# Block schedule reordered, eight weight rotations and the LayerNorm moved and split, in an eight-core Mamba-2 and FFN layer

## Chip, cores and metric

One Trainium2 chip, eight cores, each with its own 256 of the 2048 tokens. The time is device microseconds of the slowest core. In the text PE is TensorE, DVE is VectorE, ACT is ScalarE, POOL is GpSimd and SP is the queue that issues most transfers.

## What is computed

The reference, cut to its steps (L 2048 tokens, 512 wide; 64 heads of 16; state 128; FFN 2048):

```
x  = u + out_proj(rmsnorm(scan(silu(conv4(in_proj(layernorm(u)))))*silu(z)))
     dt = softplus(dt_raw + bias); decays are exp of running sums of dt*A
x  = x + ffn(layernorm(x)):
     h = fwht(x*SU_ug)/64;  h = silu(h @ Wg.T * sg*64) * (h @ Wu.T * su*64)
     y = (fwht(h*SU_dp)/64) @ Wd.T * sd*64
```

The Walsh-Hadamard transform of the 2048 hidden channels is done half on the activations (128 by 128) and half on W_down: the sixteen row tiles of W_down are multiplied by a tile_hadamard matrix, written to a scratch tensor in DRAM (rotated_dram), and read back later as dn_w_raw. One such product is called a rotation here.

## The kernel before

Every core scans all 2048 tokens of its own prefix: its own 256 in chunks of 64 with outputs, the 1792 before them only for the state that they leave. There is no exchange between cores. All matmuls that need full accuracy are made of a high and a low part (fp32r), three matmuls each.

The first phase (scan_phase) runs as follows. The own tokens are projected (project_own, eleven tiles), z is projected (project_z), and then come four blocks of earlier tokens, b = 0 to 3, of 512, 512, 512 and 256 tokens. In a block PE makes ten projections, project(b, i), of twelve matmuls; i = 0 gives dt, the others B and x. Each engine executes an order that is written out by hand; PE, ACT, DVE and POOL meet only through semaphores. What surrounds project(b, i):

- dt_rows(b) (L1347) after i = 2 transposes dt. take_dt, start_dt and finish_dt on DVE (L1006 to L1032) make softplus from it, and finish_dt ends with d_a (L1031).
- decay_sums(b) (L1354) multiplies d_a with triangles of ones, two and eight matmuls in a block of 512. It stands after project(b, AFTER_SUM[b]), and AFTER_SUM is (8, 7, 7, 8). It takes a turn of the two banks pj. ACT then takes its exponential (L864), and weights_to_end (L1034) follows on DVE.
- rows(b-1, s) (L1365) transposes x and B of the block before, weigh on DVE scales them (L1051), add_rows (L1394) adds them to the state one projection later. The slots are ROWS_AT.
- transpose_norm(b+2, k) (L1250) transposes the normalized input of the block after next, high_part on ACT and low_part on DVE split it. The slots are NORM_AT. norm(g) (L942) is the statistics, root(g) on POOL the inverse root, apply(g, i) on ACT (L672) the scaling.
- rotate(b, i) (L1270) is one rotation, in t_ps; ACT takes the result (L718), SP stores it. All sixteen stand in blocks 1 to 3, at ROT_AT.
- conv(b, pair) on DVE (L976) is the causal convolution, silu on ACT (L728) its activation. evacuate(b, i) on ACT (L710, L711) empties a bank.
- own_scan(i) in block 0 is the scan of the own tokens, with front, difference, from_state, state_sum and diagonal on PE. scale_off (L1093) and own_state (L1111) on DVE serve it.
- high_out and low_out split w_out in block 3.

After block 3 come rows(3, 0) and rows(3, 1), the last state and the output of the prefix state. rows(3, 0) uses the banks pj, so it waits for the exponentials of the sums.

The second phase (out_phase) starts when all engines have ended the first. out_tile(t) (L1892) makes eight tiles of the output projection for both halves i of the own 256 tokens. n_ps gets the mean square, POOL makes its root (L1721), DVE adds the residual (L1836), takes statistics (L1840, L1843), POOL makes the root (L1726) and DVE applies it for both halves (L1847). PE transposes (L1916), makes the input transform (L1928, L1929) and then sixteen rounds of gate_up(e), transform(e-1) and down(e-2). SP loads six pairs of gate and up tiles at the start, then three tiles of dn_w_raw. ACT's queue holds high_down(0), which waits for the first of those, ahead of the first silu of the FFN.

Of the kernel before, what the change touches and what calls it, by code (L numbers as in the profile page):

```python
# [16 lines left out]
ALU = mybir.AluOpType  # L17
# [46 lines left out]
AFTER_DT, AFTER_SUM = 2, (8, 7, 7, 8)  # L64
# [25 lines left out]
assert len(ROT_SLOTS) == NI  # L90
# [25 lines left out]
def build(nc, a, out, csd, csg, rotd):  # L116
    with ExitStack() as outer:
# [14 lines left out]
        had32 = sb("had32", [P, P])  # L132
        fv_in = outer.enter_context(nc.semaphore("ffn_vectors_in"))
        scan_phase(nc, a, ident, x1, y, z, spare, w_hi, w_lo, xt_hi, xt_lo, fv, had32, fv_in, csd, csg, rotd)
# [13 lines left out]
        out_phase(nc, a, ident, x1, y, z, spare, w_hi, w_lo, xt_hi, xt_lo, fv, had32, gu_raw, dn_raw, gu_in, dn_in,  # L148
                  load_gu, load_dn, out)
# [7 lines left out]
def scan_phase(nc, a, ident, x1, y, z, spare, w_hi, w_lo, xt_hi, xt_lo, fv, had32, fv_in, csd, csg, rotd):  # L157

    with ExitStack() as ctx:
# [85 lines left out]
        tile_had = sb("tile_hadamard", [P, P])  # L245
# [47 lines left out]
        csp_step, csp_ready, cs_written = sem("csp_step"), sem("csp_ready"), sem("cs_written")  # L293
# [35 lines left out]
        def xt_bank(g, k):  # L329

            return (t_ps, x_ps[:, 0:512], x_ps[:, 512:DI], s_ps)[k] if g < 2 else s_ps if g == 2 or g == 3 and k < 3 else t_ps
# [38 lines left out]
        def _(sp):  # L370
# [30 lines left out]
            sp.wait_ge(csp_ready, 1)  # L401
# [46 lines left out]
            for n in range(NI):  # L448
                store_rot(n)
                if 1 <= n and n + RRING - 1 < NI:  # L450
                    load_rot(n + RRING - 1)
                if n == 9:
                    sp.wait_ge(xnt_ps, KD * (NBK + 1))
                    ov = a["w_out"].rearrange("(t p) d -> p t d", p=P)
                    for i in range(2):
                        sp.dma_start(o_raw[:, i * 4:(i + 1) * 4], ov[:, i * 4:(i + 1) * 4]).then_inc(o_in, 16)
            sp.wait_ge(fv_in, 16)
            for i in range(RRING):
                sp.wait_ge(w_in[RRING + i], 16 * (1 + NI // RRING))

        @block.gpsimd
        def _(pool):
# [45 lines left out]
            def own_decays():  # L508
# [16 lines left out]
                nc.gpsimd.tensor_tensor(csp[:, 2, :], work[3][lo, :], csp[:, 1, :], ALU.subtract).then_inc(csp_ready, 1)  # L525
                pool.wait_ge(csp_ready, 1)
# [86 lines left out]
            for b in range(NBK):  # L613
                if b == 1:
                    last_times_cb(3)
                for i in range(NB):
# [27 lines left out]
                    if b == 1 and i == 7:  # L644
                        root(4)
                    if b == 2 and i % 2 == 1:
                        gate(i // 2)
                    if b == NBK - 1 and i < TI:
# [1421 lines left out]
```

## Time and profile before

| | |
|---|---|
| median of the two runs | 401.13 us (401.03 to 401.24) |
| the profiled execution, its own time | 400.95 us |
| its span, slowest core (7) | 399.1 us, the other seven 391.5 to 397.8 us |
| busy: PE, DVE, ACT, POOL | 335.1, 262.6, 205.5, 145.2 us |
| mean granted clock of PE, core 7 | 0.946 |

The profiled execution is 1.85 us longer than its span. Busy time is a union for each engine. The granted clock is a share of 2.4 GHz, so 0.5 is 1.2 GHz. In a trace row the time in square brackets is how long the engine sat idle ahead of the instruction, and behind the arrow stands what released it.

### The profile page before, as it was taken

What the parts mean: (1) busy time and instruction counts of PE and PEld (TensorE: products, weight loads), DVE (VectorE), ACT (ScalarE), POOL (GpSimd) and SP (SyncE); (2) the same over time, 40 slices, a digit from 0 to 9 for tenths busy, and PEclk for the clock granted to TensorE, in tenths of its full rate; (3) what the DMA queues carried; (4) which work ended last, traced back from release to release, by engine and by line L of the source; (5) the groups of instructions that cost most, each with busy time, mean ns of one, the idle gap of its engine ahead of it and who ended that gap; (6) DMA issues with size and microseconds to landing.
All of it is one profiled execution on the core that took longest, in us unless ns stands there. A gap on an engine that the chain in (4) does not pass through costs nothing. (4 is left out here: it accounts for less than half of the span.)

```text
span 399.1 us, 5835 instructions; the slowest of 8 cores (391.5 to 399.1 us)
## 1 busy us (share of the span) xinstructions
PE 335.1 (84%) x2044; PEld 271.8 (68%) x2044; DVE 262.6 (66%) x449; ACT 205.5 (51%) x384; POOL 145.2 (36%) x180
## 2 busy tenths in 40 slices
PE   0647897999969969999998989977494699999994
PEld 0646785687747847785775767655373689999993
DVE  2379983598897866886669776695664537344424
ACT  1347449973613963457642585373052256566631
POOL 3457540445550311031343226231203147655540
PEclk9989899999989999999999999985979599999998
DMA  7997102000002310312211281000086126643201
GB/s 161 292 308 154 54 24 59 6 3 5 4 2 73 140 29 26 105 54 90 69 53 54 72 322 55 28 26 0 0 212 237 53 80 195 202 159 118 68 0 53
DMA packets 22788, 36.38 MB, mean 91 GB/s; under 512 B 4840, under 2 KB 6120, under 8 KB 22760
## 3 DMA queue, kind: packets, MB, share of 16 engines
q1 hardware_dynamic: 20888, 34.68, 27.7%
q0 software_dynamic: 1872, 1.34, 2.3%
q8 instruction: 16, 0.26, 0.3%
q14 instruction: 12, 0.10, 0.1%
HBM read 31.89 MB, written 4.92 MB: 92 GB/s over the span
## 5 line engine op out<-in xcount | busy, mean ns | idle before, releaser
L1293 PE MATMUL pj<-xt_hi,w_hi 128*128 128x512 f32 (+4 forms) x204 | 83.0, 407 | 13.0 <-DVE dt_work L1125 5.1
L1295 PE MATMUL pj<-xt_hi,w_lo 128*128 128x512 f32 (+4 forms) x204 | 72.9, 357 | 0.0
L1294 PE MATMUL pj<-xt_lo,w_hi 128*128 128x512 f32 (+4 forms) x204 | 72.8, 357 | 0.0
L1293 PEld LDWEIGHTS pj<-xt_hi,w_hi 128*128 128x128 f32 (+1 forms) x204 | 40.1, 196 | 24.2 <-issue 14.9
L976 DVE SCALAR_TENSOR_TENSOR even_blocks<-raw,scan_vectors,even_blocks 128x256 f32<-128x256 f32 (+1 forms) x84 | 50.9, 669 | 1.0 <-ACT even_blocks L711 0.5
L1294 PEld LDWEIGHTS pj<-xt_lo,w_hi 128*128 128x128 f32 (+1 forms) x204 | 40.2, 197 | 8.7 <-issue 4.2
L1295 PEld LDWEIGHTS pj<-xt_hi,w_lo 128*128 128x128 f32 (+1 forms) x204 | 39.9, 195 | 5.8
L710 ACT ACTIVATE raw<-pj 128x512 f32<-128x512 f32 (+1 forms) x36 | 19.6, 544 | 42.8 <-PE pj L1295 42.8
L976 DVE SCALAR_TENSOR_TENSOR odd_blocks<-raw,scan_vectors,odd_blocks 128x512 f32<-128x512 f32 x54 | 40.9, 817 | 0.4 <-ACT odd_blocks L711 0.2
L1941 PE MATMUL gu_ps<-xt_hi,gu_w_hi 128*128 128x256 f32 x128 | 36.3, 283 | 0.9 <-DVE xt_lo L1865 0.9
L1943 PE MATMUL gu_ps<-xt_hi,gu_w_lo 128*128 128x256 f32 x128 | 36.2, 283 | 0.0
L1942 PE MATMUL gu_ps<-xt_lo,gu_w_hi 128*128 128x256 f32 x128 | 36.2, 283 | 0.0
L506 POOL COPY halo<-raw 128x3 f32<-128x3 f32 x27 | 7.7, 286 | 73.5 <-ACT odd_blocks L711 40.6
L1707 POOL TENSOR_TENSOR gu_w_lo<-gu_w_raw,gu_w_hi 128x512 fp32r<-128x512 f32 x16 | 21.3, 1332 | 33.9 <-ACT gu_w_hi L1742 33.8
L1405 PE MATMUL st_ps<-x_weighted,b_rows 128*128 128x512 f32 x56 | 27.5, 617 | 4.4 <-issue 3.3
L1051 DVE TENSOR_TENSOR x_weighted<-x_ps,decay_to_end 128x1024 f32<-128x1024 f32 x13 | 15.9, 1224 | 19.5 <-PE x_ps L1391 19.4
L1874 DVE SCALAR_TENSOR_TENSOR z<-gu_ps,ffn_vectors,z 128x256 f32<-128x256 f32 x16 | 7.7, 484 | 30.2 <-ACT z L1788 30.2
L1941 PEld LDWEIGHTS gu_ps<-xt_hi,gu_w_hi 128*128 128x128 f32 x128 | 24.5, 191 | 1.7 <-DVE xt_lo L1865 1.1
L1942 PEld LDWEIGHTS gu_ps<-xt_lo,gu_w_hi 128*128 128x128 f32 x128 | 24.5, 191 | 0.5
L1943 PEld LDWEIGHTS gu_ps<-xt_hi,gu_w_lo 128*128 128x128 f32 x128 | 24.5, 191 | 0.0
L500 POOL COPY raw<-halo 128x3 f32<-128x3 f32 x36 | 14.4, 404 | 24.5 <-DVE odd_blocks L976 13.1
L1713 POOL TENSOR_TENSOR w_lo<-dn_w_raw,w_hi 128x512 fp32r<-128x512 f32 x16 | 21.2, 1326 | 4.6 <-ACT w_hi L1751 4.6
(254 smaller groups left out, 778.0 us busy)
## 6 DMA issues: line engine op xcount, KB each, us to landing
rotated<-in_w_down SPq DMA_DIRECT2D x16, 256.0 KB, 3.0
rotated_dram<-rotated SPq DMA_DIRECT2D x16, 256.0 KB, 2.0
gu_w_raw<-in_w_gate SPq DMA_DIRECT2D x16, 256.0 KB, 3.5
gu_w_raw<-in_w_up SPq DMA_DIRECT2D x16, 256.0 KB, 3.8
dn_w_raw<-rotated_dram SPq DMA_DIRECT2D x16, 256.0 KB, 2.7
u_tiles<-in_u SPq DMA_DIRECT2D x3, 1024.0 KB, 12.8
odd_blocks<-in_w_in SPq DMA_DIRECT2D x10, 256.0 KB, 10.7
u_tiles<-in_w_out SPq DMA_DIRECT2D x2, 1024.0 KB, 7.8
```

Source lines behind the costliest of these rows:

```text
L710: nc.scalar.activation(raw[:, ci % NSL, HALO:HALO + size], src[:, 0:size], ACT.Copy)
L976: ins = nc.vector.scalar_tensor_tensor(acc, raw[:, ci % NSL, k:k + size], cw[:, t, k:k + 1], acc, ALU.mult, ALU.add)
L1051: nc.vector.tensor_tensor(heads(xw[n % 2]), heads(src[:]), ew[b % 2][:, 1 + s, :].unsqueeze(2).broadcast_to([P, NH, HD]), ALU.mult).then_i ...
L1293: nc.tensor.matmul(dst, hi_w[:, k, 0:m], hi[:, k], start=(k == 0), stop=False)
L1294: nc.tensor.matmul(dst, hi_w[:, k, 0:m], lo[:, k], start=False, stop=False)
L1295: ins = nc.tensor.matmul(dst, lo_w[:, k, 0:m], hi[:, k], start=False, stop=(k == KD - 1))
L1405: ins = nc.tensor.matmul(st_mem[:, h * 512:(h + 1) * 512], b_rows[n % 2][:], xw[n % 2][:, h * 512:(h + 1) * 512], start=(s == 0), stop=(s ...
L1707: nc.gpsimd.tensor_tensor(wgu_lo[:, r, 1], gu_raw[:, e % GU_RAW, 1], r32(wgu_hi[:, r, 1]), ALU.subtract).then_inc(u_lo, 1)
L1713: nc.gpsimd.tensor_tensor(wd_lo[:, n % DRING], dn_raw[:, n % DN_RAW], r32(wd_hi[:, n % DRING]), ALU.subtract)\
L1941: nc.tensor.matmul(dst, wgu_hi[:, r, half, k, :], xh_hi[:, k, :], start=(k == 0), stop=False)
L1942: nc.tensor.matmul(dst, wgu_hi[:, r, half, k, :], xh_lo[:, k, :], start=False, stop=False)
L1943: ins = nc.tensor.matmul(dst, wgu_lo[:, r, half, k, :], xh_hi[:, k, :], start=False, stop=(k == KD - 1))
```

## The change

- AFTER_SUM becomes (9, 9, 9, 9): decay_sums follows the last projection of every block, on PE, and its exponential (now exp_sums) stands behind the last evacuation of the block, on ACT.
- Eight rotations stay in blocks 1 to 3 (two, three, three). The other eight W_down tiles are loaded into the odd_blocks memory in block 3, once rows(2, 3) has read it. PE rotates them in the second phase (late_rotate) between the end of the output projection and the input transform, ACT takes them (take_late), SP stores them, and only then loads dn_w_raw.
- The last four output-projection tiles go by halves of the tokens: four tiles for half 0, then four for half 1. DVE does residual, statistics and scaling of half 0 and then of half 1, PE transposes by halves. POOL starts splitting the FFN weights only after both halves have been scaled.
- In block 1 the first transpose of the next input goes from slot 3 to 4, ACT's apply(3, t) goes behind copy_b and in two pairs, and apply(4, t) goes to block 2. In block 2 the transposes go to slots 3, 5, 7 and 8. norm(4) goes from slot 7 to 9.
- finish_dt(0) goes behind own_state(2), finish_dt(1) and (2) from slot 6 to 7, weights_to_end(0) behind the last product with C and B. norm(1) goes behind the two operations that take the own dt. The late half of silu(b-1) goes ahead of the first evacuation in blocks 2 and 3.
- high_out and low_out go one slot later, so that high_out(7) follows the last evacuation.

```diff
-AFTER_DT, AFTER_SUM = 2, (8, 7, 7, 8)
+AFTER_DT, AFTER_SUM = 2, (9, 9, 9, 9)
-ROT_AT = {1: (4, 5, 6, 7, 9), 2: (0, 1, 3, 5, 7, 9), 3: (0, 1, 3, 5, 7)}
+EARLY = 8
+LATE = NI - EARLY
+ROT_AT = {1: (5, 9), 2: (1, 4, 9), 3: (1, 3, 5)}
-NORM_AT = {(1, 3): 0, (1, 5): 1, (1, 7): 2, (1, 8): 3} | {(2, 2 * k + 2): k for k in range(4)}
+NORM_AT = {(1, 4): 0, (1, 5): 1, (1, 7): 2, (1, 8): 3, (2, 3): 0, (2, 5): 1, (2, 7): 2, (2, 8): 3}
...
 SP, scan phase
+            sp.wait_ge(x_rows, SI0[NBK - 1])
+            for n in range(LATE):
+                sp.dma_start(spare[:, n, :], wd[:, EARLY + n, :]).then_inc(late_in, 16)
...
 ACT, scan phase
                 take_rotated(b, 0)
+                if b >= 2:
+                    silu(b - 1, SPLIT + 1, NR - 1)
...
-                    if b == 1 and i == 2:
-                        for t in range(4):
-                            apply(3, t)
...
+                if AFTER_SUM[b] == NB:
+                    exp_sums(b)
...
 DVE, scan phase
-            norm(1)
             v, w1, w2, w3, w4 = (t[:] for t in work)
             dve.wait_ge(proj_ps, 1)
             nc.vector.tensor_scalar(v, pj[0][:, CONV:OC], dtb[:, 0:1], None, ALU.add).then_inc(dt_taken, 1)
             dve.wait_ge(dt_taken, 1)
             nc.vector.scalar_tensor_tensor(w1, v, -1.0, v, ALU.mult, ALU.max).then_inc(o_nabs, 1)
+            norm(1)
...
             first_times_cb(2, 1)
-            finish_dt(0)
             first_times_cb(2, 2)
             low_part(2, 3)
             scale_off(2)
             own_state(2)
+            finish_dt(0)
             conv(0, 3)
...
 SP, out phase
+            sp.wait_ge(late_in, 16 * LATE)
+            for n in range(LATE):
+                sp.wait_ge(late_done, n + 1)
+                sp.dma_start(ro[:, EARLY + n, :], spare[:, n, :]).then_inc(stored, 16)
+            sp.wait_ge(stored, 16 * LATE)
             for n in range(DN_RAW):
                 load_dn(sp, n)
...
 POOL, out phase
+            for i in range(OT):
+                pool.wait_ge(root_step, i + 1)
+                nc.gpsimd.tensor_tensor(rs[:, i:i + 1], ve[:, i:i + 1], neg_half[:, i:i + 1], ALU.pow).then_inc(rs_ready, 1)
+            pool.wait_ge(xn_done, OT)
...
 ACT, out phase
+            for n in range(FIRST):
+                take_late(n)
             for k in range(KD):
                 act.wait_ge(xnt_ps, k // 2 + 1)
...
+            for n in range(FIRST, LATE):
+                take_late(n)
...
 DVE, out phase
+            norm(0)
+            apply(0)
+            norm(1)
+            apply(1)
...
 PE, out phase (FIRST = 5)
+            def late_rotate(n):
+                if n >= 2:
+                    pe.wait_ge(late_done, n - 1)
+                nc.tensor.matmul(late_bank(n)[:], tile_had[:], spare[:, n, :], start=True, stop=True).then_inc(late_ps, 1)
+
+            pe.wait_ge(late_in, 16 * LATE)
+            late_rotate(0)
+            transpose_half(0)
+            for n in range(1, FIRST):
+                late_rotate(n)
+            transpose_half(1)
+            for n in range(FIRST, LATE):
+                late_rotate(n)
```

## Rows read from the trace of the kernel before

**Rows 1.** Busy time by stage, slowest core: us, then each engine, PE clock, DMA.

```profile
64.25:126.12 61.87, 56.49 (x469) 43.46 (x469) 47.59 (x65) 35.89 (x63) 25.37 (x31) 0.97 0.02 3
126.12:181.94 55.82, 52.52 (x305) 38.69 (x303) 43.59 (x75) 33.25 (x48) 11.19 (x26) 0.97 0.24 76
181.94:230.65 48.71, 46.95 (x209) 33.46 (x207) 34.91 (x52) 26.03 (x42) 13.56 (x23) 1.00 0.24 78
...
303.84:321.48 17.64, 7.87 (x41) 7.16 (x41) 10.33 (x18) 4.46 (x12) 3.58 (x4) 0.71 0.18 64
```

**Rows 2.** Waits of PE over the span: total us, times, longest.

```profile
PE pj L1360 <- DVE d_a L1031: 7.7, 3, 3.7
PE f_xt_ps L1916 <- DVE y L1847: 6.9, 1, 6.9
PE pj L1293 <- DVE dt_work L1125: 5.1, 1, 5.1
```

**Rows 3.** Timeline, DVE, own phase: the operation behind norm(1), and start_softplus.

```profile
24.49 0.45 DVE L1125 TENSOR_SCALAR dt_work<-pj,scan_vectors 128x256 f32<-128x256 f32 x1
...
25.89 0.29 DVE L1001 TENSOR_SCALAR dt_work<-dt_work 128x256 f32<-128x256 f32 x1 [0.49 <-ACT dt_work L819]
```

**Rows 4.** Timeline, PE, decay sums of block 0 and block 1.

```profile
117.02 1.44 PE L1360 MATMUL pj<-d_a,later 128*128 128x320 f32 x2 [3.66 <-DVE d_a L1031]
118.25 2.39 PE L1362 MATMUL pj<-d_a,ones 128*128 128x256 f32 x8
...
170.75 1.31 PE L1362 MATMUL pj<-d_a,ones 128*128 128x256 f32 x8
```

**Rows 5.** Timeline, block 1: ACT's apply(3, t), PE's add_rows, DVE's finish_dt and conv.

```profile
141.24 2.93 ACT L672 ACTIVATE u_tiles<-u_tiles,minus_mean_rstd,rstd 128x512 f32<-128x512 f32 x4 [2.09 <-POOL minus_mean_rstd L486]
...
146.45 2.47 PE L1405 MATMUL st_ps<-x_weighted,b_rows 128*128 128x512 f32 x4 [3.30 <-issue]
...
165.79 0.28 DVE L993 TENSOR_SCALAR dt_work<-dt_work 128x256 f32<-128x256 f32 x1
...
169.53 4.05 DVE L976 SCALAR_TENSOR_TENSOR even_blocks<-raw,scan_vectors,even_blocks 128x512 f32<-128x512 f32 x6
```

**Rows 6.** Timeline, PE: one rotation.

```profile
260.73 1.02 PE L1287 MATMUL t_ps<-rotated,tile_hadamard 128*128 128x512 f32 x2
```

**Rows 7.** Timeline, end of block 3.

```profile
266.15 5.09 DVE L976 SCALAR_TENSOR_TENSOR even_blocks<-raw,scan_vectors,even_blocks 128x256 f32<-128x256 f32 x9
...
269.70 1.28 ACT L728 ACT_TABLE_LOAD   x1
271.00 1.36 ACT L728 ACTIVATE even_blocks<-even_blocks 128x1024 f32<-128x1024 f32 x2
272.41 0.47 PE L1389 MATMUL s_ps<-ident,even_blocks 128*128 128x128 f32 x1 [3.60 <-ACT even_blocks L728]
```

**Rows 8.** Timeline, LayerNorm of the second phase, POOL and DVE.

```profile
303.84 1.41 DVE L1836 SCALAR_TENSOR_TENSOR x<-dn_ps,gate_rs,x 128x512 f32<-128x512 f32 x2 [4.58 <-PE dn_ps L1900]
...
307.75 2.66 POOL L1707 TENSOR_TENSOR gu_w_lo<-gu_w_raw,gu_w_hi 128x512 fp32r<-128x512 f32 x2
307.81 2.88 DVE L1847 TENSOR_SCALAR y<-x,f_mv,f_rs 128x512 f32<-128x512 f32 x2 [1.15 <-POOL f_rs L1726]
```

**Rows 9.** Groups by line, DVE: the same kind and size of operation at the start.

```profile
L957 DVE TENSOR_SCALAR u_tiles<-u_tiles,mean_var,rstd 128x512 f32<-128x512 f32 x3 | 1.5, 542 | 0.0
```

**Rows 10.** Chain of work that ended last, input transform: start, us, what.

```profile
315.41 0.21 PE hr_ps L1928
...
318.70 0.12 PE hr_ps L1928
```

**Rows 11.** DMA issues: count, KB each, median us to landing.

```profile
rotated_dram<-rotated SPq DMA_DIRECT2D x16, 256.0 KB, 2.0
dn_w_raw<-rotated_dram SPq DMA_DIRECT2D x16, 256.0 KB, 2.7
...
even_blocks<-in_w_z SPq DMA_DIRECT2D x1, 1024.0 KB, 15.0
```

More of the change, by code:

```diff
@@ L925, in _ @@
                         full_parts()
-                    if b == NBK - 1 and i <= TI:
-                        high_out(i - 1)
+                    if b == 1 and i in (2, 3):
+                        apply(3, 2 * i - 4)
+                        apply(3, 2 * i - 3)
+                    if b == NBK - 1 and i >= 2:
+                        high_out(i - 2)
                     if b == NBK - 1 and i == 7:
@@ L1213, in _ @@
                         low_part(b + 2, NORM_AT[b, i])
-                    if b < NBK - 1 and i == 6:
-                        finish_dt(b)
                     if b == NBK - 1 and i % 2 == 0:
@@ L1226, in _ @@
                         start_dt(b)
-                    if i == 7 and b == 1:
-                        norm(4)
                     if i == 9:
+                        if b == 1:
+                            norm(4)
                         conv(b, 4)
@@ L1249, in _, with norm_slot @@
         def _(pe):
+            def norm_slot(g, k):
+                return next(slot for slot in NORM_AT if slot[0] == g - 2 and NORM_AT[slot] == k)
             def transpose_norm(g, k):
@@ L1278, in rotate @@
                     pe.wait_ge(rot_done, n)
-                if b == 1 and i == 9:
-                    pe.wait_ge(xt_lo_done, KD * 4)
-                if b == 2:
-                    pe.wait_ge(xt_lo_done, KD * 4 + min(i // 2, KD))
+                pe.wait_ge(xt_lo_done, KD * 3 + sum(slot <= (b, i) for slot in NORM_AT))
                 if b == NBK - 1:
-                    pe.wait_ge(xt_lo_done, KD * 5)
                     if i >= 2:
@@ L1766, in _, with take_late @@
             high_weights(1)
+            def take_late(n):
+                act.wait_ge(late_ps, n + 1)
+                nc.scalar.activation(spare[:, n, :], late_bank(n)[:], ACT.Copy).then_inc(late_done, 1)
+            for n in range(FIRST):
+                take_late(n)
             for k in range(KD):
@@ L1915, in _, with transpose_half @@
+                hi, lo = yg_hi[:, t % YR, tok], yg_lo[:, t % YR, tok]
+                nc.tensor.matmul(o_ps[i][:], hi, wo_hi, start=(t == 0), stop=False)
+                nc.tensor.matmul(o_ps[i][:], hi, wo_lo, start=False, stop=False)
+                return nc.tensor.matmul(o_ps[i][:], lo, wo_hi, start=False, stop=(t == TI - 1))
+            def transpose_half(i):
+                pe.wait_ge(xn_done, i + 1)
+                for k in range(KD):
                     c0 = k % 2 * OWN + i * P
                     ins = nc.tensor.transpose(xt_ps[k // 2][:, c0:c0 + P], xn[:, i, k * P:(k + 1) * P], ident[:])
-                if k % 2:
-                    ins.then_inc(xnt_ps, 1)
+                    if i == OT - 1 and k % 2:
+                        ins.then_inc(xnt_ps, 1)
@@ new lines, in _ @@
+            for t in range(TI - YR):
+                for i in range(OT):
+                    ins = out_half(t, i)
+                ins.then_inc(out_done, 1)
+            for i in range(OT):
+                for t in range(TI - YR, TI):
+                    if i == 0 and t == TI - 1:
+                        pe.wait_ge(ones_set, 2)
+                        pe.wait_ge(sq_summed, TI)
+                        for h in range(OT):
+                            ins = nc.tensor.matmul(n_ps[:, h:h + 1], sqa[:, h * P:(h + 1) * P], ones[:], start=True, stop=True)
+                        ins.then_inc(norm_ps, 1)
+                    ins = out_half(t, i)
+                ins.then_inc(out_done, 1)
```

146 lines of the change are left out of this document (66 added, 80 removed).

## The prediction

> **What bounds the kernel now.** I read the share of each engine by stage first, then who waits for whom on PE, then the timeline around each long wait. The reader is to see in the stages that PE is busy 52.5 of 55.8 us in block 1 and 47.0 of 48.7 in block 2, with DVE at 43.6 and 34.9 [rows 1]. So in the blocks PE's own work and its few waits are the time. In the stage of the second LayerNorm and input transform PE is busy 7.9 of 17.6 us, at a granted clock of 0.71 [rows 1]. There a chain through DVE, POOL and ACT sets the time. The list of PE's waits names what the change touches: 7.7 us in three waits for d_a, 6.9 us for the normalized x, 5.1 us for DVE to take dt at the start [rows 2]. The FFN rounds that follow aren't touched.
>
> **The change part by part.** The sum is made against the profiled execution, 400.95 us.
>
> *Own phase.* PE's 5.1 us wait ends with L1125, which stands behind norm(1) and its input's transfer. Moved ahead, that wait is gone, but PE then runs into POOL's weight splits, whose order still has root(1) in it. What reaches further is DVE: from L1125 to the start of softplus 1.40 us pass [rows 3] that will now lie ahead of norm(1), and the convolutions behind them set when the banks come free. Value 1.4 us. Bounds: 0, if POOL stays last, and 5.1, the whole wait.
>
> *Block 0.* The sums of block 0 wait 3.66 us and then run at half clock: 1.44 and 2.39 us for the two groups, against 1.31 for the second in block 1 [rows 4]. At that ratio the ten matmuls shrink from about 3.4 to about 1.7 us (estimate from these rows). The new order puts project(0, 9), the diagonal and front(3), some 6 us of PE, ahead of them, and on DVE the scale_off and own_state that were behind finish_dt. finish_dt takes 3.7 us, from 165.79 to 169.53 in block 1 [rows 5]. By the timeline it would begin when own_state has POOL's product, and end within about 0.4 us of PE's arrival. Gain 3.66 + 1.7 - 0.4 = 4.9 us. Bounds: 2.0, if finish_dt is pulled long by POOL again, and 5.3.
>
> *Rotations.* One takes 1.02 us as a pair with about 0.1 of it overlapped [rows 6], so 0.9 of PE's time. Blocks 1, 2 and 3 lose three, three and two.
>
> *Block 1.* Gone: three rotations, 2.7 us; add_rows' wait of 3.30 us behind 2.93 us of apply(3, t), which ACT now does behind copy_b [rows 5]; and the low clock after it. This add_rows takes 2.47 us; I put the whole loss of clock there, with the transposes and part of a projection, at 1.8 us (estimate from the ratio in rows 4). The new table loads are off the path: ACT is idle over a third of the block [rows 1]. New waits: DVE has less slack once PE is faster. Followed, with conv at 4.05 us a pair and finish_dt at 3.7 [rows 5], diagonal(3) waits about 2.1 us for scale_off behind norm(3), rows(0, 2) about 0.5 for low_part, and rows(0, 3) about 2.0 for low_part(3, 2), which now stands behind finish_dt(1). Gain 2.7 + 3.3 + 1.8 - 4.6 = 3.2 us. The sums cost the same in their new place. Bounds: 0 (waits take all) and 7.8 (none).
>
> *Block 2.* Three rotations, 2.7, and 1.8 of the waits for d_a: 7.7 us in all [rows 2] less block 0's 3.66 leave 4.0, by the timeline 1.8 here and 2.3 in block 3. finish_dt(2) ahead of low_part costs transpose_norm(4, 3) about 1.1. Gain 3.4 us. Bounds 0 and 4.5.
>
> *Block 3 and its end.* One rotation before the last rows(2, s), 0.9. But silu(2) ahead of the first evacuation, with its table load of 1.28 us [rows 7], makes dt_rows wait about 0.8, since projections of 256 columns are short. At the end the last sums' wait (some 2.3 us of the 7.7) goes and the last projection ends some 3 us sooner. DVE isn't faster: its nine convolutions run from 266.15 to 271.24 without a gap [rows 7], and silu and rows(3, 0) follow them. Behind the last evacuation ACT now has high_out(7), a load, the exponential and the load for silu, about 3.5 us, which just fits in that cover; rows(3, 0) comes at 271.6 instead of 272.41 [rows 7]. Gain 0.9 - 0.8 + 0.8 = 0.9 us. Without the cover, ACT's extra 2.2 us stand on the path: bounds -2.2 and 3.1. The loads of eight tiles by SP in block 3 come behind its w_out loads and are due 40 us later; they cost nothing.
>
> The Trainium skill, ScalarE: Activation LUTs, What ACT_TABLE_LOAD costs, gives about 1.28 us for the load and a drain of 1.38 more for each switch of set. The trace has the load at 269.70 and the silu at 271.00 [rows 7], so 1.28 and no drain. By the page the last chain would be 2.8 us longer, block 3's first wait 1.4.
>
> *Second phase.* Half 0 of the output projection ends 12 matmuls sooner, but its root is later: the mean square's matmuls now have fifteen others of 0.23 us behind them, 3.5 us, and ACT and POOL need 1.3 of that, so DVE starts 2.2 us ahead of its old 303.84 [rows 8], at about 301.65 (estimate from the timeline, on the old clock). Residual and statistics took 1.41 us for two halves and about the same again; the scaling took 2.88 for two, beside POOL's first splits of 2.66 [rows 8]; the same operation took 0.54 alone [rows 9]. With POOL held back, a half is 0.7 + 0.65 + 0.3 + 0.7 + 0.54, some 3.0 us, and two end at 307.7 instead of 310.7. PE meanwhile rotates; transpose_half(1) stands behind five rotations (5 x 0.9 and a transpose from 303.8: 308.9), so half of these 3 us is lost again. The last rotation waits for ACT's take_late(5) behind its four copies, and the input transform starts at about 313.0 instead of 314.65. It gains again by its clock: 17 of its 32 matmuls ran at 0.21 us a piece, the later ones at 0.12 [rows 10], after PE had been idle 6.9 us [rows 2]. PE is no longer idle that long; 17 x 0.09 = 1.5, with the shorter hand-offs 1.9. Gain 1.7 + 1.9 = 3.6 us. Bounds: 1.6 (clock stays low) and 5.4.
>
> The Trainium skill, SBUF — State Buffer, Who interferes with whom, says that a DVE operation of this kind and a GpSimd operation hold one pair of ports for a whole instruction, and the second one blocks. By that rule the trace agrees with 1.44 against 0.54 us.
>
> *Store and reload.* The eighth rotation is taken at about 313.8. Store 2.0 and load 2.7 us [rows 11], with issue times, put the first dn_w_raw at about 319.7. ACT needs it ahead of the first silu at about 321.1. Cover 1.4 us; cost nothing, and beyond the cover it costs one for one.
>
> *Sum.* 1.4 + 4.9 + 3.2 + 3.4 + 0.9 + 3.6 = 17.4 us. 400.95 - 17.4 = 383.55; the median lies 0.18 above the profiled run, so **383.7 us**.
>
> **The rivals.** *A: DVE's queue takes the blocks' gain.* The waits that I put at 4.6 and 1.1 us grow until blocks 1 and 2 gain nothing. For it: DVE is at 78% of block 1 [rows 1], and each of its steps is moved closer to a PE that comes sooner. Against: 72% in block 2, and waits of DVE for PE there. 383.7 + 6.6 = 390.3 us.
>
> *B: the late rotations aren't hidden.* If all eight lie on the path to the transform, 7.2 us, against 3.0 for the LayerNorm and 1.5 for the clock: the phase loses 2.7 instead of gaining 3.6, 390.0 us. For it: PE's order has five of them ahead of the second transposes. Against: PE idles 6.9 us there in one wait [rows 2], and two of the rotations stand ahead of any normalized half.
>
> *C, the other side: the round trip through DRAM.* The slowest landing in the rows is 15.0 us [rows 11]. If store and load each take that, the first dn_w_raw lands at 343.8, 22.7 us late, and ACT stands before its first silu: 406.4 us, slower than before. It decides from a round trip of 6 us on, and makes the kernel slower from about 24 us. Against: that landing was in the crowded start; here 0.18 of the DMA time is used [rows 1].
>
> *D: a drain with each table switch.* As a mechanism here: ACT's queue 1.4 us longer at two switches in each of blocks 1 and 2, at block 3's first evacuation and at the end, all on the path: up to 6 x 1.4 = 8.4, 392.1 us. The skill's page on ScalarE above states such a drain.
>
> *E: the change doesn't do what it says*, as the sums' waits return behind the last projection because finish_dt is later too: 7.7 us back, 391.4 us. That can happen where finish_dt(b) stands one slot later, but a projection and an add_rows, 4.5 us, now lie between.
>
> **How the numbers follow.** Forecast 0.68; A 0.12, B 0.07, C 0.04, D 0.03, E 0.06. The six terms' bounds give half-widths of 2.6, 1.7, 3.9, 2.3, 2.7 and 1.9 us; as independent errors 6.3. Range **376.5 to 391.5 us**, a little wider than that, to take in A, B and E. A measurement of this kernel can tell about 2%, 8.0 us, from no change; faster by more means below 393.1. Two of A, B, D, E together, or C in part, end between: **faster 0.88, same 0.10, slower 0.02**.
>
> **What would show it.** PE's three waits for d_a are gone or below 1 us. add_rows in block 1 has no wait of 3.3. PE waits for low_part or scale_off in block 1, about 4 us in all. From the start of one dt projection to the next: about 57, 52.6, 45.3 us. The scaling in the second phase takes about 0.55 us. The input transform runs at full clock throughout. ACT's high_down(0) doesn't wait long for its transfer. The prediction is wrong if new waits of PE in the blocks pass 10 us, if rows(3, 0) follows the exponential by more than the convolutions, or if the first FFN silu waits.

## The result and the profile after

The changed kernel takes 396.86 us in the median of 11 executions (394.93 to 416.62), the kernel before 401.94 us in 10 on the same chips (399.69 to 409.33). The ratio is 0.986, with a 95% interval of 0.983 to 0.989. So it is faster by 1.4%. By the 2% bound that the prediction set itself this counts as "same", where "faster" had a chance of 0.88. The forecast was 383.7 us, range 376.5 to 391.5: the direction was right, the size was not, and the time lies outside the range. In some executions of every kernel the cores of one die show a lower granted clock and the time is some per cent longer, so ratios leave these out, stages in the experiments are medians of the cores without it, and where a median below lies far above its lowest time, the lowest is the one to read.

The profiled execution took 396.07 us; its slowest core is core 3, with a span of 394.3 us. First the same stages as in [rows 1] and the waits of PE, as in [rows 2]. The second block 0 line is that of core 5.

```profile
61.38:120.17 58.79, 56.48 (x468) 42.93 (x469) 42.73 (x62) 36.53 (x64) 25.27 (x30) 0.97 0.10 27
120.17:179.77 59.60, 51.61 (x299) 38.67 (x298) 47.09 (x80) 31.95 (x44) 11.70 (x26) 0.94 0.09 31
179.77:229.13 49.36, 46.30 (x202) 33.42 (x201) 37.77 (x54) 27.23 (x40) 16.05 (x29) 0.97 0.22 72
300.50:316.58 16.08, 14.60 (x66) 8.97 (x64) 9.12 (x20) 8.97 (x20) 3.98 (x4) 1.00 0.43 155
```

```profile
60.74:117.94 57.20, 54.93 (x469) 42.24 (x469) 42.73 (x62) 36.54 (x64) 25.53 (x30) 1.00 0.09 25
```

```profile
PE pj L1370 <- DVE d_a L1044: 4.3, 2, 3.8
PE t_ps L1297 <- DVE xt_lo L974: 4.2, 1, 4.2
...
PE s_ps L1399 <- ACT even_blocks L734: 3.4, 1, 3.4
PE t_ps L1281 <- DVE xt_lo L974: 3.0, 1, 3.0
PE t_ps L1500 <- issue: 2.4, 2, 1.8
...
PE s_ps L1399 <- DVE xt_lo L974: 2.0, 1, 2.0
```

Against the slowest core of before, stage by stage, each from the start of one marked matmul to the next:

| stage | before | after | gain | forecast |
|---|---|---|---|---|
| up to block 0 | 64.25 | 61.38 | 2.9 | 1.4 |
| block 0 | 61.87 | 58.79 | 3.1 | 4.9 |
| block 1 | 55.82 | 59.60 | -3.8 | 3.2 |
| block 2 | 48.71 | 49.36 | -0.65 | 3.4 |
| block 3 up to rows(3, 0) | 41.76 | 41.77 | 0.0 | 0.9 |
| rows(3, 0) to the first gate_up | 49.07 | 45.68 | 3.4 | 3.6 |
| the rest, and what lies outside the span | 79.47 | 79.49 | 0.0 | 0 |

The sum is 4.9 us, the whole difference of the two profiled executions. Of the 12.5 us that are missing against the forecast, 7.0 lie in block 1 and 4.0 in block 2. In the list of waits the 3.3 us of add_rows and the 6.9 us of the second LayerNorm are gone, as forecast. In their place stand waits for DVE's low parts (xt_lo), 9.2 us in three, and one wait of 3.8 us for d_a, where the longest of before was 3.7. The 5.1 us wait for dt in the own phase is gone too, but waits there for ACT to empty a bank (L695) grew from 2.2 us to 5.2 us in four.

**Block 1.** The timelines of DVE and PE around the longest of them:

```profile
146.20 4.06 DVE L989 SCALAR_TENSOR_TENSOR even_blocks<-raw,scan_vectors,even_blocks 128x512 f32<-128x512 f32 x6
...
150.50 1.75 DVE L1015 RECIPROCAL dt_work<-dt_work 128x256 f32<-128x256 f32 x1
...
153.20 0.69 DVE L974 TENSOR_TENSOR xt_lo<-s_ps,xt_hi 128x512 fp32r<-128x512 f32 x1
```

```profile
154.04 2.04 PE L1297 MATMUL t_ps<-rotated,tile_hadamard 128*128 128x512 f32 x2 [4.25 <-DVE xt_lo L974]
155.09 1.42 PE L1303 MATMUL pj<-xt_hi,w_hi 128*128 128x512 f32 x1
...
157.14 0.39 PE L1303 MATMUL pj<-xt_hi,w_hi 128*128 128x512 f32 x1
```

PE stands before rotate(1, 5). The low part that releases it reads s_ps, another bank than the rotation's t_ps. It isn't needed for the rotation: the new wait in rotate (L1293; e1 below shows the line) counts all low parts with a slot `<= (b, i)`, so that of its own slot too. On DVE that one stands behind a pair of convolutions (4.06 us) and the operations of start_dt. Behind the wait the rotation takes 2.04 us instead of 1.02 [rows 6], and the projection's first matmuls are slow until 157.14: the granted clock is 0.51 in these 3.1 us. rows(0, 3) later waits 1.96 us, where the forecast had 2.0, and the diagonal 1.79, where it had 2.1 (the profile names no releaser, L1500; DVE's scale_off, behind norm(3), ends just ahead of it). rows(0, 2), put at 0.5, doesn't wait, as PE has stood before it.

**Block 2.** DVE and POOL ahead of PE's wait in transpose_norm(4, 3), and that wait:

```profile
200.75 6.29 DVE L989 SCALAR_TENSOR_TENSOR odd_blocks<-raw,scan_vectors,odd_blocks 128x512 f32<-128x512 f32 x6
...
218.83 1.37 DVE L1044 TENSOR_TENSOR d_a<-dt_work,scan_vectors 128x256 f32<-128x256 f32 x1
220.12 0.41 DVE L974 TENSOR_TENSOR xt_lo<-t_ps,xt_hi 128x256 fp32r<-128x256 f32 x1
```

```profile
200.21 1.94 POOL L598 TENSOR_TENSOR state<-state,decay_to_end 128x1024 f32<-128x1024 f32 x1
202.11 1.73 POOL L607 TENSOR_TENSOR y<-y,z 128x512 f32<-128x512 f32 x1
...
218.46 1.46 POOL L607 TENSOR_TENSOR y<-y,z 128x512 f32<-128x512 f32 x1
```

```profile
220.59 0.44 PE L1281 MATMUL t_ps<-ident,u_tiles 128*128 128x128 f32 x2 [2.99 <-DVE xt_lo L974]
```

DVE has no pause from 199.61 to here. Six convolutions take 6.29 us instead of 4.05 [rows 5], and the last operation of finish_dt 1.37 instead of 0.42 us, each while POOL runs a tensor operation. That is 3.2 us more than the undisturbed times, about the wait. Most of it isn't new. The six convolutions in the same place of the kernel before:

```profile
204.82 5.95 DVE L976 SCALAR_TENSOR_TENSOR odd_blocks<-raw,scan_vectors,odd_blocks 128x512 f32<-128x512 f32 x6
```

So 1.9 us of the 3.2 stood in the trace of before already; there finish_dt came behind the low part of its slot, not ahead of it.

**End of block 3.** PE, then DVE, POOL and ACT:

```profile
266.04 0.76 PE L1370 MATMUL pj<-d_a,later 128*128 128x192 f32 x2 [3.76 <-DVE d_a L1044]
...
270.90 0.47 PE L1399 MATMUL s_ps<-ident,even_blocks 128*128 128x128 f32 x1 [3.35 <-ACT even_blocks L734]
```

```profile
260.44 2.07 DVE L1008 SCALAR_TENSOR_TENSOR dt_work<-dt_work 128x128 f32<-128x128 f32 x3
...
262.87 1.17 DVE L1010 TENSOR_SCALAR dt_work<-dt_work 128x128 f32<-128x128 f32 x1
264.08 1.25 DVE L1011 SCALAR_TENSOR_TENSOR dt_work<-dt_work 128x128 f32<-128x128 f32 x1
...
266.50 3.89 DVE L989 SCALAR_TENSOR_TENSOR even_blocks<-raw,scan_vectors,even_blocks 128x256 f32<-128x256 f32 x9
```

```profile
260.42 1.29 POOL L612 TENSOR_TENSOR w_lo<-u_tiles,w_hi 128x512 fp32r<-128x512 f32 x1
262.55 2.63 POOL L612 TENSOR_TENSOR w_lo<-u_tiles,w_hi 128x512 fp32r<-128x512 f32 x2 [0.84 <-ACT w_hi L811]
```

```profile
267.93 1.28 ACT L734 ACT_TABLE_LOAD   x1
269.22 1.62 ACT L734 ACTIVATE even_blocks<-even_blocks 128x1024 f32<-128x1024 f32 x2
```

The sums come behind the last projection, PE comes sooner, and DVE doesn't: finish_dt(3) ends at 265.98, so PE waits longer than before. POOL's splits of w_out, one slot later now, fall beside finish_dt(3), which ends 36.9 us into the block instead of 35.0, and no longer beside the nine convolutions, which take 3.89 us instead of 5.09 [rows 7]. rows(3, 0) starts 41.77 us into the block where it was 41.76.

**Second phase.** DVE's two scalings, PE's rotations and the start of the input transform:

```profile
303.05 0.55 DVE L1876 TENSOR_SCALAR y<-x,f_mv,f_rs 128x512 f32<-128x512 f32 x1 [0.67 <-POOL f_rs L1745]
...
306.05 0.55 DVE L1876 TENSOR_SCALAR y<-x,f_mv,f_rs 128x512 f32<-128x512 f32 x1 [0.66 <-POOL f_rs L1745]
```

```profile
304.15 3.70 PE L1962 MATMUL gu_ps<-odd_blocks,tile_hadamard 128*128 128x512 f32 x8
307.68 0.60 PE L1939 MATMUL f_xt_ps<-ident,y 128*128 128x128 f32 x4
...
311.05 0.67 PE L1981 MATMUL hr_ps<-xt_hi,had 128*128 128x256 f32 x1
311.56 0.28 PE L1982 MATMUL hr_ps<-xt_lo,had 128*128 128x256 f32 x1
```

Each half takes DVE 3.0 us, the scaling 0.55 where it was 1.44. The second transposes stand behind the five rotations, and the transform runs at full clock from its second matmul on, as forecast. Counted from rows(3, 0), DVE starts 1.8 us sooner than in [rows 7, 8], where 2.2 were forecast. ACT takes the first dn_w_raw at 317.21 without a wait.

### The profile page after: what moved, and what is told of

Its sections match the earlier page's. It is cut to its first block and busy times, and to the rows that moved or that the text cites. A ratio compares the mean times of both kernels' runs of the same rounds, so it can differ in the third digit from the quotient of the medians.

```text
span 394.3 us, 5838 instructions; the slowest of 8 cores (388.7 to 394.3 us)
## 1 busy us (share of the span) xinstructions
PE 335.2 (85%) x2044; PEld 268.7 (68%) x2044; DVE 261.8 (66%) x451; ACT 210.9 (54%) x388; POOL 144.2 (37%) x180
## 5 line engine op out<-in xcount | busy, mean ns | idle before, releaser
L1303 PE MATMUL pj<-xt_hi,w_hi 128*128 128x512 f32 (+4 forms) x204 | 81.5, 400 | 12.1 <-ACT even_blocks L695 5.2
L989 DVE SCALAR_TENSOR_TENSOR even_blocks<-raw,scan_vectors,even_blocks 128x256 f32<-128x256 f32 (+1 forms) x84 | 50.6, 667 | 0.2
L1304 PEld LDWEIGHTS pj<-xt_lo,w_hi 128*128 128x128 f32 (+1 forms) x204 | 39.3, 193 | 8.1 <-issue 3.7
L1305 PEld LDWEIGHTS pj<-xt_hi,w_lo 128*128 128x128 f32 (+1 forms) x204 | 39.2, 192 | 6.2 <-issue 0.6
L1415 PE MATMUL st_ps<-x_weighted,b_rows 128*128 128x512 f32 x56 | 27.4, 616 | 1.2 <-DVE x_weighted L1064 1.0
L506 POOL COPY raw<-halo 128x3 f32<-128x3 f32 x36 | 15.7, 439 | 22.4 <-DVE odd_blocks L989 15.6
L1733 POOL TENSOR_TENSOR w_lo<-dn_w_raw,w_hi 128x512 fp32r<-128x512 f32 x16 | 21.3, 1329 | 4.6 <-ACT w_hi L1771 4.6
## 6 DMA issues: line engine op xcount, KB each, us to landing
odd_blocks<-in_w_in SPq DMA_DIRECT2D x10, 256.0 KB, 12.5
```

Of the source, the lines that this page charges most:

```text
L989: ins = nc.vector.scalar_tensor_tensor(acc, raw[:, ci % NSL, k:k + size], cw[:, t, k:k + 1], acc, ALU.mult, ALU.add)
L1303: nc.tensor.matmul(dst, hi_w[:, k, 0:m], hi[:, k], start=(k == 0), stop=False)
L1304: nc.tensor.matmul(dst, hi_w[:, k, 0:m], lo[:, k], start=False, stop=False)
L1305: ins = nc.tensor.matmul(dst, lo_w[:, k, 0:m], hi[:, k], start=False, stop=(k == KD - 1))
L1415: ins = nc.tensor.matmul(st_mem[:, h * 512:(h + 1) * 512], b_rows[n % 2][:], xw[n % 2][:, h * 512:(h + 1) * 512], start=(s == 0), stop=(s ...
L1733: nc.gpsimd.tensor_tensor(wd_lo[:, n % DRING], dn_raw[:, n % DN_RAW], r32(wd_hi[:, n % DRING]), ALU.subtract)\
```

## The experiments

The comparisons are made on stages. A ratio stands where there were executions enough to form one.

| run | us, median (lowest) | ratio to before, 95% | block 1 | block 2 | block 3 to rows(3, 0) |
|---|---|---|---|---|---|
| changed kernel | 396.86 (394.93) | 0.986 (0.983 to 0.989) | 59.7 | 49.3 | 42.0 |
| e1_rot_wait | 398.27 (387.37) | | 52.8 | 49.3 | 42.0 |
| e2_low_first | 389.29 (387.79) | 0.971 (0.965 to 0.977) | 58.5 | 46.0 | 42.0 |
| e5_finish3_early | 401.93 (390.30) | 0.977 (0.964 to 0.989) | 59.7 | 48.5 | 39.2 |
| e7_all_three | 392.17 (387.58) | 0.974 (0.947 to 1.000) | 50.6 | 46.0 | 39.2 |
| e16_filler | 399.25 (397.62) | | 56.4 | 49.3 | 42.0 |
| e10_sums_back | 389.44 (388.92) | 0.972 (0.967 to 0.976) | 56.3 | 46.3 | 40.9 |
| e12_exp_first | 379.15 (378.52) | 0.945 (0.942 to 0.948) | 50.6 | 46.0 | 38.4 |
| e4_last_slot8 | 397.78 (396.47) | 0.991 (0.988 to 0.994) | 60.4 | 49.3 | 43.8 |
| e14_all_slot8 | 390.80 (378.52) | | 50.6 | 46.0 | 38.4 |
| e15_sums_back | 382.81 (378.60) | | 52.5 | 46.3 | 38.1 |
| e6_pool_free | 396.54, one | | 59.7 | 49.3 | 42.0 |
| e8_no_late_work | 395.90, one | | 59.7 | 47.7 | 42.0 |

(Stages in us; block 3 is taken up to the first of the x transposes of rows(3, 0), 0.27 us behind the start in the table above.)

**The wait in rotate.**

```
-  pe.wait_ge(xt_lo_done, KD * 3 + sum(slot <= (b, i) for slot in NORM_AT))
+  pe.wait_ge(xt_lo_done, KD * 3 + sum(slot < (b, i) for slot in NORM_AT))
```

> The changed kernel, but a rotation waits only for the low parts of earlier slots, those that have read t_ps; the rotation of slot (1, 5) no longer waits for low_part(3, 1), which reads s_ps. Theory 1 (the new waits are places in DVE's queue, each with its own price): the wait of 4.25 us before that rotation goes, and with it the half clock behind it (the rotation at 2.04 instead of 1.0 us, project(1, 6) about 1 us longer); rows(1..) in slot 6 then wait up to 1 us for the same low part; block 1 is 4.5 to 6 us shorter, the kernel at a ratio of about 0.972 to the kernel before. Rival 1 (DVE's load bounds block 1): the wait only moves to slots 6 and 8, block 1 gets less than 1.5 us shorter, ratio 0.983 or more.

```profile
116.07:168.82 52.75, 48.43 (x300) 36.40 (x298) 46.02 (x77) 32.10 (x44) 11.12 (x25) 1.00 0.10 32
```

One character gives block 1 back 7.0 us: 52.75 us on core 3, 54.3 on the cores that still have a stretch of half clock; the forecast was 52.6. PE's idle time falls from 8.0 to 4.3 us (stage less busy), its busy time from 51.6 to 48.4 though it does the same work: that is the clock, granted at 1.00 instead of 0.94. Of the wait 0.57 us came back, before rows(0, 2), as the prediction had it; the rest didn't, so DVE's load isn't the bound of this block. The edit reaches this one rotation alone, since no other has a low part in its own slot.

**Low parts ahead of finish_dt in slot 7**, all blocks (`if i == 7: finish_dt(b)` moved behind weigh and low_part):

> The changed kernel, but in slot 7 DVE does low_part (and weigh) ahead of finish_dt(b). Theory 1: the waits of PE for low_part in front of rows(0, 3), 1.96 us, and of transpose_norm(4, 3), 2.99 us, go, with some 2 us of half clock behind them; the sums at slot 9 still find d_a ready; blocks 1 and 2 together 5 to 7 us shorter, ratio about 0.97 to the kernel before. Rival 1 (load): d_a or the next weigh is late instead, gain under 1.5 us, ratio 0.983 or more.

```profile
175.21:221.22 46.01, 44.69 (x202) 32.17 (x201) 37.46 (x57) 27.16 (x40) 16.53 (x29) 1.00 0.26 80
```

Block 2 falls from 49.3 to 46.0 us. The wait of 2.99 us is gone and nothing like it has come, but for 1.24 us for the weighted x. The six convolutions still take 6.29 us here, so it was the order that made PE wait. Block 1 gains only 1.2 us, as rotate still waits there (4.3 us). The two blocks together gain 4.5 us where 5 to 7 were expected. The kernel gains 7.6 us: the stage from rows(3, 0) to the first gate_up takes some 44.1 us on some cores and 45.3 to 46.0 on others, with the same work in it, and five of the eight cores have the shorter form here, three in the changed kernel.

**finish_dt(3) one slot sooner**, `if i == (6 if b == NBK - 1 else 7): finish_dt(b)`:

> The changed kernel, but finish_dt(3) stands at slot 6, ahead of the last weigh, where DVE idles 3.1 us. Theory 1: PE's wait of 3.76 us for d_a at the end of block 3 falls under 0.5, DVE's last convolutions end about 3 us sooner, and rows(3, 0) starts 2 to 3 us sooner: from block 3's start to it 39 to 40 us instead of 42.0; ratio about 0.979. Rival 2 (ACT's chain behind the last evacuation, with two table loads, is the bound at the end): the 42.0 us shrink by less than 1 us, ratio 0.984 or more.

```profile
249.91 0.94 DVE L1008 SCALAR_TENSOR_TENSOR dt_work<-dt_work 128x128 f32<-128x128 f32 x3
...
251.22 0.23 DVE L1010 TENSOR_SCALAR dt_work<-dt_work 128x128 f32<-128x128 f32 x1
251.48 0.29 DVE L1011 SCALAR_TENSOR_TENSOR dt_work<-dt_work 128x128 f32<-128x128 f32 x1
```

The same five operations take 1.46 us where they took 4.49 in the changed kernel, since they no longer fall beside POOL's splits. The wait for d_a in block 3 is gone, rows(3, 0) comes 2.8 us sooner. It now waits 5.04 us for the silu. DVE's nine convolutions, 6.03 us here beside two of POOL's splits, end at 264.36, and ACT, which makes the exponential and two table loads without a pause, reaches the last silu at 264.49; so which of the two is late next isn't shown. By its time alone this version's gain over before is unclear (0.964 to 0.989); the stage shows it.

**All three.**

> All three edits together. Theory 1: the gains add, 5 + 6 + 2.5 us less what overlaps, 11 to 13 us below the changed kernel, ratio 0.953 to 0.96 to the kernel before. Rival 1: DVE is then the bound in block 1, and the sum stays under 6 us, ratio 0.97 or more.

Blocks 1, 2 and 3 take 50.6, 46.0 and 39.2 us. Block 1 gains 9.1 us where e1 and e2 alone gave 7.0 and 1.2; with both waits gone four cores of eight have the full clock through the whole block, and six in e12 (1.00 in its rows, below). The interval of the kernel's ratio reaches 1.000: its time is inconclusive by itself, and e12, which holds all three edits, settles it.

**More work in place of the wait.** The changed kernel with four more matmuls of the same rotation, overwritten by the real one, ahead of the wait in rotate(1, 5):

```
+  if (b, i) == (1, 5):
+      pe.wait_ge(xt_lo_done, KD * 3 + sum(slot < (b, i) for slot in NORM_AT))
+      for _ in range(4):
+          nc.tensor.matmul(t_ps[:], tile_had[:], rot_slot(n), start=True, stop=True)
   pe.wait_ge(xt_lo_done, KD * 3 + sum(slot <= (b, i) for slot in NORM_AT))
```

> The changed kernel with work added and nothing taken away: in block 1, slot 5, four more matmuls of the same rotation (their product is overwritten) stand ahead of the wait of 4.25 us for the low part; they need what the slots ahead deliver, and take 4 x 0.9 = 3.6 us, so they fit in it. It measures the half clock behind the wait by itself. In the changed kernel a rotation and the first three products of projection 6 run at half clock from 154.04 to 157.14 on core 3, 1.5 us more than at full clock. If TensorE's standing still is what lowers the clock, block 1 is 1.5 us shorter with more work in it (58.2 us instead of 59.7), or 3.1 us if the later wait of 1.96 us then passes without a low clock as well. If the clock falls for another reason, or the fillers aren't hidden: 59.7 us, or up to 63 us.

Core 6 in the timeline of PE, and its block 1:

```profile
147.63 3.60 PE L1296 MATMUL t_ps<-rotated,tile_hadamard 128*128 128x512 f32 x8
151.94 1.13 PE L1301 MATMUL t_ps<-rotated,tile_hadamard 128*128 128x512 f32 x2 [0.72 <-DVE xt_lo L974]
152.50 0.80 PE L1307 MATMUL pj<-xt_hi,w_hi 128*128 128x512 f32 x1
153.14 0.40 PE L1308 MATMUL pj<-xt_lo,w_hi 128*128 128x512 f32 x1
```

```profile
118.18:174.55 56.37, 51.93 (x307) 37.91 (x306) 45.99 (x77) 31.95 (x44) 11.12 (x25) 1.00 0.12 41
```

DVE delivers when it did, the rotation starts at the same place, and block 1 is 3.3 us shorter (56.4 us on six of eight cores, 58.0 on two) with 3.6 us more of matmuls in it. The wait before rows(0, 3), 1.94 us here, passes without a low clock as well on the six, the second of the two cases that were expected. So nearly half of the 7.0 us of e1 was clock: 4.25 us of wait less the 0.57 that came back make 3.7, and some 3.3 are what PE ran at half clock behind this wait and behind the one of 1.96 us. Only the stage is read here, not the time of the whole kernel.

**The sums of blocks 1 and 2 back**, AFTER_SUM = (9, 7, 7, 9), finish_dt of those blocks in slot 6 behind the low parts:

> The changed kernel with the time-step sums of blocks 1 and 2 where they were before (behind projection 7, and VectorE's second half of softplus behind the parts of slot 6), those of blocks 0 and 3 as changed. Theory: the move gains where the sums waited for VectorE (block 0, block 2's 1.8) and costs where the low parts now stand behind it, so without it block 1 loses its waits of 4.25 and 1.96 us and the half clock behind them (from 59.7 to about 53 us), block 2 its wait of 2.99 but gets back 1.8 for d_a (about 47.5 us instead of 49.3): span some 8 us shorter, 382 us. Rival, VectorE's whole load: the waits only change their names, 59 and 49 us stay, the time too. Second rival, the sums do want a later place: waits for d_a of 2 to 4 us in both blocks take back half, 386 to 388 us.

The theory was wrong in one point here: the wait of 4.26 us in rotate(1, 5) stays, since finish_dt isn't what stands ahead of that low part. Block 1 takes 56.3 us instead of the 53 expected and the kernel 389.4 instead of 382. The other waits did what the theory says (1.96 and 2.99 gone, 1.48 for d_a back in block 2).

**The exponential of the sums ahead of the copy of the rotated tile**, on top of all three:

```
+  if i == AFTER_SUM[b] == NB:
+      exp_sums(b)
   take_rotated(b, i)
```

> The version with the three earlier edits together (rotate asks for the low parts ahead of its slot alone; the low part ahead of softplus's second half; that half one slot sooner in block 3), and the exponential of the sums ahead of the copy of a rotated tile in slot 9. Blocks 50.6 and 46.0 us on undisturbed cores without this edit. With it TensorE's wait of 1.0 us for the exponential at the start of block 3 goes, and that block is up to 1 us shorter; cores 373 to 377 us, the kernel about 379 us where no die is disturbed, ratio 0.945 to 0.95. If ScalarE only hands the 1 us on to the evacuations (its chain of copies, with two table loads, is the bound there), no change: 380 us.

```profile
118.37:168.95 50.58, 48.21 (x300) 36.48 (x298) 44.80 (x75) 32.55 (x45) 11.45 (x24) 1.00 0.10 34
168.95:214.94 45.99, 44.64 (x203) 32.19 (x201) 37.45 (x57) 27.96 (x42) 16.61 (x29) 1.00 0.24 80
```

PE's 1.06 us at the start of block 3 for the exponential is gone, the block is 0.85 us shorter, and the kernel takes 379.15 us: ratio 0.945, the best version, faster than both kernels. Compared with the changed kernel PE's busy time in block 1 is 3.4 us less for the same work, its idle time 5.6.

**Where the sums stand, once the rest is right.** Two kernels from e12, with AFTER_SUM = (9, 9, 9, 8) and (9, 7, 7, 9), and the first of these on the changed kernel itself:

> The changed kernel with the sums of the last block alone behind projection 8 again, as before. In the changed kernel they wait 3.76 us for d_a behind projection 9, as VectorE is late and stretched there, and the last projection starts 32.9 us into the block and rows(3, 0) 9.15 us later. Behind projection 8 they meet VectorE 1.45 us sooner (a projection of 256 columns) and wait 5.2 us, then projection 9 follows: its tile is evacuated 1.5 us later than now, and VectorE's convolutions and the silu behind it. Theory: from the block's start to rows(3, 0) 42.5 to 43.5 us instead of 42.0, the kernel 396.5 to 398.5 us where 396.9 were measured, so the move of the last sums was worth up to 1.5 us. Rival: the convolutions queue in any case, and 42.0 us stay (no worth); second rival, a loss: ScalarE's exponential and loads lie earlier, and rows(3, 0) comes 1 us sooner.

> The version with the four edits (379 us) with the last block's sums behind projection 8 again. There d_a is ready ahead of both places, so what is left is ScalarE's order: the exponential with its table load falls ahead of the last evacuation instead of behind it. Theory: VectorE's convolutions set the end of the block; the last evacuation is up to 1.6 us later (load 1.28 and exponential 0.33), rows(3, 0) 0.5 to 1.5 us later than 38.4 us into the block, the kernel 380 us, not told apart from 379. Rival: if ScalarE's loads behind the last evacuation (load, exponential, load, 2.9 us) are what rows(3, 0) waits for, it comes 1 us sooner.

> The version with the four edits with the sums of blocks 1 and 2 behind projection 7 again, as before the change, and softplus's second half behind the parts of slot 6. Theory: once the low parts don't stand behind it, the place of the sums costs and gains little: the wait of 1.5 us for d_a in block 2 returns, and the wait of 1.3 us for the weighted x there goes. Block 1 50 to 51 us, block 2 45.5 to 46.5 us, the kernel 378.5 to 380 us. Rival: the move was what made room for VectorE, and the blocks are 2 us or more longer without it (383 us).

On the changed kernel the old place costs 1.8 us up to rows(3, 0) (43.8 us, where 42.5 to 43.5 were expected), but the next stage, to the first gate_up, takes 43.6 us instead of 45.2. PE's clock is the difference that I can see: 0.66 instead of 0.50 in the first five us of the output projection. The changed kernel has both forms too, 0.66 and 43.9 us on three of its cores, so this isn't the edit's doing as far as is shown, and why the clock rose sooner isn't settled. The kernel's time, 396.5 at the lowest, can't be told from the changed kernel's. From e12 the old place gives 38.4 us, the same to 0.1, and 378.5 us. So the move of the last block's sums is worth nothing measurable. The sums of blocks 1 and 2 could stand in either place too: 378.6 to 379.0 us, though block 1 is longer with them back, 52.5 us where 50 to 51 were expected (51.0 on the cores at full clock, where e12 has 50.6).

**The second phase.** First without POOL's `pool.wait_ge(xn_done, OT)`:

> The changed kernel without GpSimd's wait for the normalized halves in the second phase, so that its first weight splits may run beside VectorE's two normalizations. The split of a gate and an up tile took GpSimd 2.66 us before, and the two scalings beside it 1.44 us each; in the changed kernel they take 0.55 each. If it is GpSimd's tensor operation that stretched them: at least one scaling takes 1 to 1.5 us again, and from the first output matmul to the first gate and up matmul about 1 us is lost (22.5 to 23.5 us up to the input transform, 28 to 29 up to gate and up). If the scaling was slow for another reason (both halves at once): 0.55 each as now, and no change of the stage.

```profile
306.57 1.49 DVE L1875 TENSOR_SCALAR y<-x,f_mv,f_rs 128x512 f32<-128x512 f32 x1 [0.67 <-POOL f_rs L1745]
```

```profile
306.50 2.69 POOL L1727 TENSOR_TENSOR gu_w_lo<-gu_w_raw,gu_w_hi 128x512 fp32r<-128x512 f32 x2
```

The scaling beside POOL's operation takes 1.49 us instead of 0.55: the cause was seen rightly. But the stage stays the same (22.46 us from the first output matmul to the transform, 28.0 to gate_up), as PE has its rotations ahead of the second transposes. The page SBUF — State Buffer, Who interferes with whom, of the Trainium skill says that of a DVE operation in a mode with two ports, as a TENSOR_SCALAR can have, and a GpSimd operation the one which comes second is blocked for the other's whole instruction; the trace agrees here, and in block 3 as well, where a TENSOR_SCALAR of 0.23 us takes 1.17 and ends with POOL's first split.

Then without the late rotations (eight matmuls and eight copies left out, tiles stored unrotated):

> The changed kernel without the eight late rotations themselves: TensorE's eight matmuls and ScalarE's eight copies are left out, and the tiles go to memory unrotated (this part of the computation is missing). It prices what the late rotations cost the second phase. My working had half of the LayerNorm's 3.0 us lost behind five rotations and the last one waiting for its bank: without them the input transform starts 1.5 to 2.5 us sooner (from the first output matmul 20 to 21 us instead of 22.5). By the rival that none of it is hidden it would start about 6 us sooner. Hidden altogether: no change. The clock may speak against a gain, as TensorE then stands idle for 2 to 3 us ahead of the transposes: then the transform runs at half clock and the gate and up matmuls start no sooner.

```profile
309.57 0.55 PE L1971 MATMUL hr_ps<-xt_hi,had 128*128 128x256 f32 x1 [2.50 <-DVE xt_lo L1889]
309.93 0.41 PE L1972 MATMUL hr_ps<-xt_lo,had 128*128 128x256 f32 x1
...
313.93 0.28 PE L1971 MATMUL hr_ps<-xt_hi,had_neg 128*128 128x256 f32 x1
```

The transform starts 1.3 us sooner (21.3 us behind the first output matmul), runs its first two thirds at half clock, and gate_up starts where it did: 28.15 us against 28.08. Both kernels have cores with a shorter form of this stage as well, 27.4 us here against 27.3; the medians, 27.5 and 28.0, differ since five cores have it here and three there. So eight rotations, some 7 us of PE's work in this phase (the eight of 304.15 are four rotations, 3.70 us; the other four the same again, less overlaps), cost it nothing that can be measured: what they take they pay back by keeping the clock up.

## Why the prediction missed

Of the six terms those of the own phase, block 0 and the second phase came out near their size, the last of them in total only. What failed is the list of new waits in block 1 first of all, then the size of the one in block 2, and the end of block 3.

**Own phase**, forecast 1.4: right, 1.8 us by the medians of the eight cores (2.9 on the slowest ones, as core 7 of before started late). The wait for dt is gone; what PE ran into is less POOL's splits (2.3 us, before 2.5), as I had it, than ACT's emptying of the banks (5.2 us, before 2.2).

**Block 0**, forecast 4.9: the wait for d_a fell from 3.66 to 0.58 us (forecast 0.4), the block to 57.2 us on cores whose clock is 1.00 there, a gain of 4.7. Core 3 and others have 58.8: they begin the block at a clock of 0.57 (its first 4 us), behind PE's wait of 2.3 us for z, which core 5 has too. The wait was sized rightly; the clock at the block's start, 1.6 us, had no term.

**Block 1**, forecast 3.2, measured -3.8: the step that failed is the list of new waits, "diagonal(3) waits about 2.1 us", "rows(0, 2) about 0.5", "rows(0, 3) about 2.0". These came about, at 1.79, 0.57 (in e1, once PE isn't held ahead of it) and 1.96. A fourth, in rotate(1, 5), wasn't in it. It stands in the change, though not in the cut of the diff that is printed ahead of the prediction, as a `<=` against NORM_AT, and (1, 5) is in both lists of slots. I priced a rotation by its matmul and the low parts by who transposes them, and never asked what the rotation itself waits for: 4.25 us, less the 0.57 that rows(0, 2) waits without it, and some 3.3 more by the half clock. With that wait gone the block takes 52.75 us where 52.6 had been forecast. The two removed terms were right: PE's busy time falls by 4.3 us from before to e12, forecast 2.7 + 1.8.

**Block 2**, forecast 3.4, measured -0.65: the wait "about 1.1" for transpose_norm(4, 3) measured 2.99, as I had followed DVE with its undisturbed times [rows 5] and it was stretched by 3.2 us beside POOL, 1.9 of them already in the trace of before. That the stretch makes the size of the wait is worked out from the rows; no run takes the stretch away. The order alone removes it (e2). The half clock behind it added 1.6 on five of the eight cores (49.3 us against 47.7). And exp_sums(2) behind the copy of a rotated tile made block 3 wait 1.06 us, which no step had. The three rotations were worth 2.3 us of PE's busy time, forecast 2.7.

**Block 3 and its end**, forecast 0.9, measured 0.0: "the last sums' wait goes" failed. A projection of 256 columns, 1.45 us, doesn't cover DVE's lateness when PE comes sooner by as much and five of DVE's operations are stretched by 3.0 us beside POOL's splits, which the change had moved there. The other half held: DVE's convolutions and the silu set rows(3, 0); what costs is not PE's wait but DVE's lateness, as the convolutions stand behind finish_dt (2.8 us in e5). The page ScalarE: Activation LUTs, What ACT_TABLE_LOAD costs, of the Trainium skill adds a drain of 1.38 us; here again silu follows the load's start by 1.29 us, so the load alone is paid.

**Second phase**, forecast 3.6, measured 3.4: right in total. Clock and scaling behaved as forecast; by e6 the freed scaling is hidden behind rotations, so its term paid nothing. That leaves the hand-off by halves and the clock to pay; no run takes these two apart.

**The rivals.** A (390.3) came nearest in what was seen and is not what happened: DVE's queue did hold PE, but by the order of a few operations and one condition, not by its load; DVE does the same work in e12, and PE's waits in block 1 come to 2.4 us. E came in block 3 alone, and not for its reason, as finish_dt(3) has its old slot there. B, C and D didn't happen; that D's 392.1 lies nearest to the 396.9 measured means nothing. The bound that I gave the sum was too narrow since it had only the sizes of known waits in it: block 1 alone left its bounds (0 to 7.8) by 3.8 us. The condition written down, PE's new waits in the blocks above 10 us, is met: 1.79, 4.25, 1.96, 2.99 and 1.06 make 12.05.

## What to carry to other kernels

When work is moved, read what each moved instruction waits for in its new place, against every table of slots that the condition counts; an inclusive bound on one's own slot puts another engine's whole queue ahead. Put the operation that releases somebody ahead of one that nobody waits for yet: three such edits and one `<=` took the ratio from 0.986 to 0.945, some 17 us, where the whole change as made was worth 5. Price a new wait of PE of 2 to 4 us with the half clock that can follow it, 0 to 3 us here, and a DVE operation with the time that it takes beside POOL, here two to five times its own for a short one, half as much again for six long ones.

## What the hardware showed that I had not expected

- Work added in a wait made the kernel's stage shorter: 3.6 us of matmuls, block 1 down by 3.3 us, granted clock 1.00 instead of 0.94.
- Cores of one kernel differ by steps of about 1.6 us in a block (57.2 or 58.8, 47.7 or 49.3, 50.6 or 52.1 us), with the granted clock at 1.00 or 0.97, though their waits are alike: in block 2 of the changed kernel all eight wait 3.0 us, and five lose clock behind it. A forecast for one core can't be finer than that.
- Three tensor operations of POOL beside five short ones of DVE lengthen DVE's by 3.0 us in all; single ones go from 0.23 to 1.17 and from 0.29 to 1.25 us.
